# A Mamba and mixture-of-experts layer on eight cores: products of VectorE joined over two PSUM banks

**Trace summary.** One profiled execution on the slowest core, in us unless ns is written; L12 is line 12 of the kernel. 1 busy time (PEld: TensorE's weight loads), 2 busy tenths in 40 slices (PEclk: granted clock), 3 DMA queues, 4 the chain that ended last, 5 costly groups with the idle time before them and its releaser, 6 DMA issues.

```text
span 111.7 us, 1148 instructions; the slowest of 8 cores (108.6 to 111.7 us)
## 1 busy us (share of the span) xinstructions
PE 88.1 (79%) x257; PEld 39.6 (35%) x261; DVE 94.4 (84%) x150; ACT 72.4 (65%) x177; POOL 72.8 (65%) x102
## 2 busy tenths in 40 slices
PE   3999999987899849990199997855999934878860
PEld 2434443433453212340124342212438921213750
DVE  0263685875999999999999999999999999999950
ACT  0303316899999996999995789897400699990000
POOL 4070696808605989935998999999920678965500
PEclk9999589999999999999959999996569999999997
DMA  1798000003499000069993300400000000000011
GB/s 34 225 174 245 12 0 0 3 15 79 162 201 345 13 0 0 4 76 128 140 401 128 136 0 0 158 30 0 0 0 0 6 0 0 6 0 0 0 47 62
DMA packets 6071, 7.90 MB, mean 71 GB/s; under 512 B 2092, under 2 KB 3587, under 8 KB 6060
## 3 DMA queue, kind: packets, MB, share of 16 engines
q1 hardware_dynamic: 5752, 7.39, 26.0%
q10 hardware_dynamic: 308, 0.39, 1.1%
HBM read 7.47 MB, written 0.31 MB: 70 GB/s over the span
## 4 chain that ended last, share of the span: by engine, by line
issue 29%; POOL 23%; PE 20%; DVE 19%; ACT 4%; POOLq 0%; DVEq 0%
POOL hc L686 16%; PE bu L1125 6%; DVE bu L995 4%; DVE ring L1020 4%; PE bu L1083 4%; POOL w_input L595 3%; POOL soft L610 2%; PE y L1206 2%; DVE w_decay L1010 2%; PE bu L1142 2%; DVE dt L962 1%; DVE x_tok L874 1%; PE pre_bank L1287 1%; DVE dt L1053 1%; PE bu L1128 1%
## 5 line engine op out<-in xcount | busy, mean ns | idle before, releaser
L686 POOL TENSOR_TENSOR hc<-ring,C_all 128x512 f32<-128x512 f32 x30 | 38.9, 1313 | 10.2 <-DVE ring L1020 10.1
L1206 PE MATMUL y<-hc,early_s 128*128 128x512 f32 x60 | 35.1, 690 | 7.1 <-POOL hc L686 4.8
L1020 DVE TENSOR_TENSOR_SCAN ring<-ring,w_decay,bu 128x512 f32<-128x512 f32 x32 | 39.6, 1266 | 0.1
L763 ACT ACTIVATE ring<-dt,early_s 128x512 f32<-128x512 f32 x32 | 21.0, 710 | 1.2 <-POOL hc L686 1.2
L995 DVE TENSOR_TENSOR bu<-dtu,spread 128x512 f32<-128x512 f32 x32 | 20.3, 681 | 0.0
L1206 PEld LDWEIGHTS y<-hc,early_s 128*128 128x128 f32 x60 | 12.0, 215 | 19.9 <-POOL hc L686 13.4
L756 ACT ACTIVATE w_input<-dt,early_s 128x76 f32<-128x76 f32 (+7 forms) x32 | 12.7, 399 | 7.7 <-DVE w_decay L1010 7.7
L1098 PE MATMUL spread<-split_BC,pick 128*128 128x512 bf16 x12 | 4.9, 408 | 9.5 <-DVE bu L995 8.8
L1010 DVE TENSOR_TENSOR_SCAN w_decay<-w_decay,w_input 128x616 f32<-128x616 f32 (+2 forms) x3 | 10.3, 3425 | 0.0
L747 ACT ACTIVATE w_decay<-dt,early_s 128x56 f32<-128x56 f32 (+7 forms) x32 | 10.2, 399 | 0.0
L1098 PEld LDWEIGHTS spread<-split_BC,pick 128*128 128x128 bf16 x16 | 1.6, 104 | 19.7 <-DVE bu L995 16.8
(11 more groups left out here) (184 smaller groups left out, 145.7 us busy)
## 6 DMA issues: line engine op xcount, KB each, us to landing
C_all<-BC_rows SPq DMA_DIRECT2D x8, 512.0 KB, 9.1
late_s<-late SPq DMA_DIRECT2D x1, 704.0 KB
B_near<-BC_rows SPq DMA_DIRECT2D x1, 392.0 KB, 8.5
B_deep<-BC_rows SPq DMA_DIRECT2D x1, 300.0 KB, 5.7
x_tok<-x SPq DMA_DIRECT2D x1, 256.0 KB, 4.4
out<-x_tok SPq DMA_DIRECT2D x2, 128.0 KB, 2.7
B_near<-BC_rows SPq DMA_DIRECT2D x1, 224.0 KB, 5.0
early_s<-early ACTq DMA_DIRECT2D x1, 192.0 KB, 4.2
```

Of the source, the lines that this page charges most:

```text
L686: pool.tensor_tensor(hc[:, k % HC_SLOTS, :], ring[:, k % RING, :], C_all[:, n % C_SLOTS, :], ALU.mult).then_inc(S["hc_done"], 1)
L763: act.activation(ring[:, k % RING, :], dt[:, h, OWN], ACT.Exp, scale=A[:, h * NS + s:h * NS + s + 1]).then_inc(S["dA_done"], 1)
L1020: dve.tensor_tensor_scan(ring[:, k % RING, :], ring[:, k % RING, :], bu[h][:, :], enters, ALU.mult, ALU.add).then_inc(S["h_done"], 1)
L1206: pe.matmul(y[k % DC][:, :], ident, hc[:, k % HC_SLOTS, :], start=False, stop=False, skip_group_check=True).then_inc(S["hc_used"], 1)
```

**Starting point.**

| | before |
|---|---|
| time, median of 3 runs | 113.5 us (113.06 to 114.15) |
| the profiled execution: time, span of its slowest core | 113.5 us, 111.7 us |
| spans of the 8 cores | 108.6 to 111.7 us |
| VectorE (DVE) busy | 94.4 us, 84% of the span |
| TensorE (PE) busy | 88.1 us, 79% |
| GpSimd (POOL) busy | 72.8 us, 65% |
| ScalarE (ACT) busy | 72.4 us, 65% |

**Reference program.**

```python
xn = layernorm(x)                               # x: 2 x 2048 x 128
# Mamba branch: 256 channels d (two halves of 128), 16 states s
u, z = split(xn @ W_in.T)
u = silu(conv(u) + conv_b)
dt_r, Bm, Cm = split(u @ W_x.T)
dt = softplus(dt_r @ W_dt.T + b_dt)
h[t, d, s] = exp(dt[t, d] * A[d, s]) * h[t-1, d, s] + dt[t, d] * u[t, d] * Bm[t, s]
y[t, d] = sum_s h[t, d, s] * Cm[t, s]
attn = ((y + u * D) * silu(z)) @ W_out.T
# experts: top 2 of 8 by sigmoid scores, normalised to gate_full
e_out = sum_e gate_full[:, e] * (gelu(xn @ W1[e] + b1[e]) @ W2[e] + b2[e])
out = x + attn + e_out + gelu(xn @ Ws1 + bs1) @ Ws2 + bs2
```

**Patch.** The two PSUM banks `bu0` and `bu1` become one tensor of two banks, and so do `post_bank` and `pre_bank`. From the second state on, the input products of both halves are one instruction over 128x1024, in which the row of B is read twice by a broadcast view. The four gate products become two, after the scans of steps 18 and 20 (before: 18, 18, 20, 21). The two instructions that finish dt of the early columns (128x488 each) become one; for that `dt0` and `dt1` trade banks. A bank that is drained by a joined instruction is signalled by the semaphore of `post_bank` alone.

```diff
-PRE_ITEMS = ["conv1", "dt0", "ffn1", "ffn3", "gate1", "gate3"]
-POST_ITEMS = ["conv0", "x_dbl", "dt1", "ffn0", "ffn2", "shared", "gatesT", "gate0", "gate2"]
+PRE_ITEMS = ["conv1", "dt1", "ffn1", "ffn3", "gate1", "gate3"]
+POST_ITEMS = ["conv0", "x_dbl", "dt0", "ffn0", "ffn2", "shared", "gatesT", "gate0", "gate2"]
+
+
+WITH_POST = {"dt1": "dt0", "gate1": "gate0", "gate3": "gate2"}
...
-DVE_AT = {'route': (5, 7, 8, 9, 10), 'dt': 9, 'asked': 30, 'gate': (18, 18, 20, 21)}
+DVE_AT = {'route': (5, 7, 8, 9, 10), 'dt': 9, 'asked': 30, 'gate': (18, 20)}
...
-        bu = [bank("bu%d" % c) for c in range(DC)]
+        bu_both = ctx.enter_context(nc.psum_tensor("bu", [P, DC, T], F32))
+        bu = [bu_both[:, c, :] for c in range(DC)]
...
-        pre_bank, post_bank = bank("pre_bank"), bank("post_bank")
+        post_pre = ctx.enter_context(nc.psum_tensor("post_pre", [P, DC, T], F32))
+        post_bank, pre_bank = post_pre[:, 0, :], post_pre[:, 1, :]
...
+        def emptied(item):
+
+            if item in WITH_POST:
+                return S["post_drained"], post(WITH_POST[item])
+            if item in PRE_ITEMS:
+                return S["pre_drained"], sum(1 for i in PRE_ITEMS[:pre(item)] if i not in WITH_POST)
+            return S["post_drained"], post(item)
...
             def input_term(k):
                 s, h = state_of(k)
                 n = k // DC
-                if k < DC:
-                    dve.wait_ge(S["dtu_done"], k + 1)
+                dve.wait_ge(S["dtu_done"], k + 1)
                 if h == 0:
                     dve.wait_ge(S["spread_done"], n + 1)
-                if n:
-                    dve.wait_ge(S["h_done"], k - DC + 1)
                 dve.tensor_tensor(bu[h][:, :], dtu[:, h, :], spread[n % 2][:, :], ALU.mult).then_inc(S["bu_done"], 1)
+
+            def input_terms(n):
+
+                dve.wait_ge(S["spread_done"], n + 1)
+                dve.wait_ge(S["h_done"], DC * n)
+                over_halves = spread[n % 2][:, :].rearrange("p (o t) -> p o t", o=1).broadcast_to([P, DC, T])
+                dve.tensor_tensor(bu_both[:, :, :], dtu[:, :, :], over_halves, ALU.mult).then_inc(S["bu_done"], DC)
...
-            def apply_gate(e):
-                bank, filled, drained, n = place("gate%d" % e)
-                dve.wait_ge(filled, n)
-                dve.tensor_tensor(hid[:, e, :], hid[:, e, :], bank[:, :], ALU.mult).then_inc(drained, 1)
+            def apply_gates(e):
+                dve.wait_ge(S["post_filled"], post("gate%d" % e))
+                dve.wait_ge(S["pre_filled"], pre("gate%d" % (e + 1)))
+                dve.tensor_tensor(hid[:, e:e + 2, :], hid[:, e:e + 2, :], post_pre[:, :, :],
+                                  ALU.mult).then_inc(S["post_drained"], 1)
...
-                if k % DC == 0:
+                if k == 0:
                     for h in range(DC):
-                        input_term(k + h)
+                        input_term(h)
+                elif k % DC == 0:
+                    input_terms(k // DC)
...
                     dve.wait_ge(S["deep_soft"], 1)
-                    for h in range(DC):
-                        bank, filled, drained, n = place("dt%d" % h)
-                        dve.scalar_tensor_tensor(dt[:, h, DEEPER], bank[:, 0:DW], 0.0, soft[:, h, 0:DW], ALU.max, ALU.add).then_inc(drained, 1)
+                    dve.scalar_tensor_tensor(dt[:, :, DEEPER], post_pre[:, :, 0:DW], 0.0, soft[:, :, 0:DW], ALU.max,
+                                             ALU.add).then_inc(S["post_drained"], 1)
                 for e, at in enumerate(DVE_AT["gate"]):
                     if at == k:
-                        apply_gate(e)
+                        apply_gates(2 * e)
...
             def pre_free(item):
-                pe.wait_ge(S["pre_drained"], pre(item) - 1)
+                pe.wait_ge(*emptied(PRE_ITEMS[pre(item) - 2]))
```

More of the change, by code:

```diff
@@ L656, in _ @@
                 if k == POOL_AT["dt"]:
-                    pool.wait_ge(S["pre_drained"], pre("dt0"))
-                    pool.wait_ge(S["post_drained"], post("dt1"))
+                    pool.wait_ge(S["post_drained"], post("dt0"))
                     window_dtu(DEEPER, 1)
@@ L829, in _ @@
                         if g == DEEP:
-                            act.wait_ge(S["pre_drained"], pre("dt0"))
-                            act.wait_ge(S["post_drained"], post("dt1"))
+                            act.wait_ge(S["post_drained"], post("dt0"))
                         for h in range(DC):
@@ L1211, in experts @@
                 if n == 0:
-                    pe.wait_ge(S["pre_drained"], pre("gate3"))
                     pe.wait_ge(S["post_drained"], post("gate2"))
@@ L1227, in background @@
                     bank, filled, drained, n = place(item)
-                    if n > 1:
-                        pe.wait_ge(drained, n - 1)
+                    if item in PRE_ITEMS:
+                        pre_free(item)
                     pe.wait_ge(S["post_drained"], post("x_dbl"))
@@ L1234, in background @@
                     bank, filled, drained, n = place(item)
-                    pe.wait_ge(drained, n - 1)
+                    (pre_free if item in PRE_ITEMS else post_free)(item)
                     pe.matmul(bank[:, :], w1_s[:, e * P:(e + 1) * P], xnT[:, OWN], start=True, stop=True).then_inc(filled, 1)
```

**Forecast.** The prediction took VectorE to bound the scan stage: 18 joined pairs gain 1.1 to 1.4 us, about 22 exposed waits cost 2.6 to 2.8 us. Sum: plus 1.5 us, so 115.0 us, range 113.7 to 116.0.

**Outcome.** Change in run time: +3.9%.

| | before | after |
|---|---|---|
| time, median of 6 runs | 113.38 us | 118.0 us (117.36 to 118.59) |
| ratio | | 1.0391, 95% interval 1.0355 to 1.0428 |
| the profiled execution: time, span of its slowest core | 113.5 us, 111.7 us | 118.59 us, 116.6 us |
| one state of the scan loop on VectorE | 3.53 us | 3.95 us |
| the loop on VectorE, first ring scan to the products behind the last | 72.48 us | 76.49 us |

A ratio compares only executions in which no die was slowed, so it need not be the quotient of the two medians. "One state" is one of the 16 states of the scan, two steps of the loop: from the start of its input products to the start of those of the next state, where nothing else stands between.

The account below looks back on a forecast made before the run.

Parts of the forecast that it names:

- That VectorE sets the pace in the loop: From about 31 us to the scan loop's end VectorE has practically no idle time; stream changes move the end nearly one for one.
- The gain of a joined instruction: On VectorE, a joined product without any wait saves 0.06 to 0.08 us; 18 joined pairs give 1.1 to 1.4 us.
- The number of exposed waits: In the scan loop, about 22 waits between joined product and neighbouring scan stay unhidden, costing 2.6 to 2.8 us.
- The price of one exposed wait: In the scan loop, a dependent instruction starts after the earlier one's end, losing about 0.12 us each time, judged from dt and dtu.

**Why the prediction was wrong in size.**

The direction and the mechanism were right: the forecast was 115.0 us (113.7 to 116.0), slower because joining two products makes each of them wait for its neighbour. The measured time is 118.0 us against 113.38. The main cause is this: in most states VectorE now waits twice for its own instruction just ahead, and with split products that carry the same two waits the kernel took 118.66 us, while with split products and the old waits it took 114.03 us.

**That VectorE sets the pace in the loop.** Right. The scan loop on VectorE grew from 72.48 to 76.49 us, by 4.01, and the time by 4.6 us.

**The gain of a joined instruction, 0.06 to 0.08 us, 18 times.** Right. Where nothing is waited for, two split products advanced VectorE by 1.18 us (46.82 to 48.00 in the kernel before) and the joined one by 1.12 us (47.84 to 48.96 after); a pair of gate products 1.18 and 1.12 us, dt 1.15 and 1.08 us. At 0.06 us that is about 1.1 us. The two lines of VectorE's timeline before:

```profile
46.82 1.27 DVE L995 TENSOR_TENSOR bu<-dtu,spread 128x512 f32<-128x512 f32 x2
48.00 1.73 DVE L1010 TENSOR_TENSOR_SCAN w_decay<-w_decay,w_input 128x616 f32<-128x616 f32 x1
```

**The number of exposed waits, about 22.** Nearly right. Counted were the waits that no other instruction and no later wait hides. The trace has 12 gaps ahead of joined products and 11 ahead of scans. The last one ahead of a product was to be hidden by the wait for y, the sum that TensorE makes. On four cores it is; on the core shown and the three others VectorE still sits idle for 0.24 us in front of the instruction that reads y (0.21 us before), so there 23 waits count.

**The price of one exposed wait, 0.12 us.** This is the step that failed. In the loop it was 0.23 to 0.24 us: scan pair to product 2.59 us instead of 2.36, product to scan 1.36 us instead of 1.12. The price came from one pair ahead of the loop in the trace before, the product dtu (28.79 us) behind the instruction that finishes dt (28.07 us), where the dependent instruction starts 0.03 us after the end of the other. That was a dependent pair, but not the same kind of wait. There the wait for dt stands first of three, and the separate instruction ahead of the product is over (27.9 us, 50 ns) before the instruction that finishes dt has started (28.07 us), so the wait for dt is not in it:

```profile
L983 DVEq EVENT_SEMAPHORE  x2: 50/50/50, 27.9 to 29.4; - x2
```

In the loop the wait for the neighbour stood last of two or three, and the separate instruction stood in the gap (39.80 to 39.85 us between scan and product). With the wait for the neighbour put first in each list, and nothing else changed, the gap from product to scan fell from 0.13 to 0.03 us and the time to 116.11 us. With the joined product also counting by 1, so that its separate instruction no longer waited for the scans (21 ns, before 1173 to 3383 ns), the gap from scan to product, which had been 0.14 us and with the new order 0.10 us, fell to 0.04 us, a state took 3.75 us and the kernel 115.67 us. In that kernel a wait costs 0.13 to 0.14 us (2.49 us instead of 2.36, 1.26 instead of 1.12), close to the 0.12 us, and the kernel is 1.98 us slower than the one before (113.69 us on its chip), where 1.5 us were forecast.

The trace shows what the longer gap consists of: in the changed kernel the sequencer's row of 0.05 us stands in it, with 0.03 us ahead of it and 0.04 us behind. Where the separate instruction does not wait for the neighbour, no such row stands in the gap, and it is 0.03 to 0.04 us.

With the measured price the sum closes on the core shown: 23 times 0.235 is 5.4 us, less 1.1 us for 18 joined instructions is 4.3 us. The three window scans of the loop took 10.0 us instead of 10.3, which no run explains, and that leaves 4.0 us; the loop became 4.01 us longer. The sum of the forecast was 2.7 less 1.2, or 1.5 us.

**What is left, about half a microsecond.** It lies behind the loop, on some of the cores. In the profiled executions the span of the slowest core grew by 4.9 us (111.7 to 116.6), of which 0.8 lie behind the loop. On the core shown, the last two additions of the kernel waited 1.39 and 0.64 us for TensorE, against 0.38 and 0.47 us before. These are the lines of VectorE's timeline after:

```profile
110.57 0.17 DVE L923 TENSOR_REDUCE flag<-spread 1x1 int32<-1x32 f32 x1
112.13 0.42 DVE L1088 TENSOR_TENSOR x_tok<-post_pre,x_tok 128x256 f32<-128x256 f32 x1 [1.39 <-PE post_pre L1303]
113.20 0.42 DVE L1088 TENSOR_TENSOR x_tok<-post_pre,x_tok 128x256 f32<-128x256 f32 x1 [0.64 <-PE post_pre L1303]
```

And this is what the engines did on that core in that stretch, by windows of 105 to 112 us (columns: length, busy us of each engine with the number of instructions, granted TensorE clock, DMA share, GB/s):

```profile
105.00:112.00 7.00, 7.00 (x31) 4.95 (x31) 5.47 (x9) 0.00 (x0) 2.31 (x3) 0.66 0.00 1
```

TensorE is busy all the time at a mean granted clock of 0.66; in the 15 us ahead of it, it had been busy for 10.1 us at 0.81. Four other cores of the same execution end as they did before, with 0.38 and 0.47 us, and the remaining three with 0.49 and 0.64 or 0.65 us. That the lower clock makes the longer waits is not shown, and why it fell on this core stays open.

**What to carry to other kernels.**

Two short independent instructions on a saturated engine can be cheaper than one joined one: each hides the other's wait (0.1 us of idle time ahead of all 32 scans before, 1.6 us after), and here the joined one gained 0.06 us and paid 0.23 us twice in most states. Even with its waits at the lower price it lost: 115.67 us against 113.69 us. Before joining, look at what stands between producer and consumer on that engine, and at the start-to-start time of the neighbours rather than at the busy time. Where an instruction must wait for its neighbour, put that wait first in its list (here the gap from product to scan fell from 0.13 to 0.03 us) and let the instruction raise its counter by 1 (from scan to product 0.10 to 0.04 us), and take the price of a wait from a pair whose wait has the same place.

**What the runs showed of the hardware that was not expected.**

- The same wait of VectorE for its own instruction just ahead has two prices. Where the separate instruction ahead of the next one does not hold the wait, the next one starts 0.03 to 0.04 us after the end of the earlier one (product to scan with the wait put first, scan to product with the count of 1 besides); where it does, 0.10 to 0.14 us (0.13 and 0.14 in the changed kernel, 0.10 from scan to product with the order alone changed). Without such a wait it starts some 0.1 us before that end, even where a separate instruction stands ahead of it (product to scan in the kernel before, 36.87 and 36.96 us).
- An instruction of VectorE that reads or writes two PSUM banks pays nothing for it that can be seen: 1.225 us for the joined input product of 1024 columns and 1.195 us for the joined gates, against 0.681 us and 0.67 us for 512, and with nothing to wait for it advances the engine by 0.06 us less than two.
